# A transformer block on eight cores: activation tables, the first stage's order, and warming products

**Profiler page.** One profiled execution on the slowest core, in us unless ns is written; L12 is line 12 of the kernel. 1 busy time (PEld: TensorE's weight loads), 2 busy tenths in 40 slices (PEclk: granted clock), 3 DMA queues, 4 the chain that ended last, 5 costly groups with the idle time before them and its releaser, 6 DMA issues.

```text
span 121.6 us, 2445 instructions; the slowest of 8 cores (119.8 to 121.6 us)
## 1 busy us (share of the span) xinstructions
PE 107.5 (88%) x921; PEld 84.2 (69%) x921; DVE 83.0 (68%) x194; ACT 72.0 (59%) x116; POOL 71.9 (59%) x61
## 2 busy tenths in 40 slices
PE   0099989999999997999996999959969999999990
PEld 0099865768898885676664677758447788988870
DVE  2799415899766836797875675796894899990022
ACT  2980747597196799999699599997452000302000
POOL 8995034489999799229699999989970000000000
PEclk9999999999999999999999999999985999999999
DMA  3999999999997999994394919597300000000011
GB/s 88 157 310 310 323 327 325 246 288 257 297 300 156 275 324 247 325 320 160 63 238 122 243 36 317 66 317 224 122 3 0 0 5 0 0 0 0 0 43 43
DMA packets 13255, 20.92 MB, mean 172 GB/s; under 512 B 1542, under 2 KB 4870, under 8 KB 13244
## 3 DMA queue, kind: packets, MB, share of 16 engines
q1 hardware_dynamic: 13088, 20.62, 59.9%
q10 hardware_dynamic: 156, 0.14, 0.4%
HBM read 20.50 MB, written 0.26 MB: 171 GB/s over the span
## 4 chain that ended last, share of the span: by engine, by line
PE 78%; DVE 11%; ACT 5%; issue 4%; ACTq 1%
PE ps L1536 10%; PE ps L362 9%; PE ps L364 9%; PE ps L363 9%; PE ps L1219 7%; PE ps L1298 5%; PE ps L1358 3%; PE ps L1328 3%; PE ps L1391 3%; PE ps L1119 3%; PE ps L1198 3%; DVE w_lo L978 2%; PE ps L1138 2%; PE ps L1142 2%; PE ps L1180 2%
## 5 line engine op out<-in xcount | busy, mean ns | idle before, releaser
L488 POOL TENSOR_TENSOR wq_lo<-wq_raw,wq_hi 128x512 fp32r<-128x512 f32 x10 | 15.1, 1524 | 9.7 <-ACT wq_hi L602 9.7
L362 PE MATMUL ps<-wq_hi,h_lo 128*128 128x512 f32 x36 | 15.6, 434 | 0.1
L364 PE MATMUL ps<-wq_hi,h_hi 128*128 128x512 f32 x36 | 14.2, 394 | 0.0
L1219 PE MATMUL ps<-silu_pad 128*128 128x128 f32 x46 | 8.7, 369 | 6.1 <-DVE silu_pad L793 6.1
L363 PE MATMUL ps<-wq_lo,h_hi 128*128 128x512 f32 x36 | 14.1, 391 | 0.0
L1219 PEld LDWEIGHTS ps<-silu_pad 128*128 128x128 f32 x46 | 8.2, 277 | 6.5 <-DVE silu_pad L793 6.1
L1536 PE MATMUL ps<-w,hid_t 128*128 128x256 f32 x56 | 12.4, 379 | 0.0
L697 ACT ACTIVATE probs<-ps 128x512 f32<-128x512 f32 (+1 forms) x16 | 11.0, 703 | 2.0 <-PE ps L1334 1.9
L1536 PEld LDWEIGHTS ps<-w,hid_t 128*128 128x128 f32 x56 | 10.5, 190 | 1.3
L939 DVE CUSTOM_DVE_ANT_0 masked<-ps,mask_late 128x512 bf16<-128x512 f32 x16 | 10.7, 688 | 0.6 <-PE ps L1298 0.5
L743 ACT ACTIVATE hid_t<-ps 128x512 f32<-128x512 f32 (+1 forms) x4 | 2.1, 543 | 14.9 <-PE ps L1522 14.9
(11 more groups left out here) (164 smaller groups left out, 274.2 us busy)
## 6 DMA issues: line engine op xcount, KB each, us to landing
wm<-in_wmod SPq DMA_DIRECT2D x4, 1024.0 KB, 8.4
w<-in_w1t SPq DMA_DIRECT2D x3, 1024.0 KB, 7.0
w<-in_w2t SPq DMA_DIRECT2D x3, 1024.0 KB, 6.5
wm<-in_wmod SPq DMA_DIRECT2D x4, 512.0 KB, 9.0
wq_raw<-in_qkv_w SPq DMA_DIRECT2D x2, 1024.0 KB, 12.3
xk<-in_x_keys SPq DMA_DIRECT2D x4, 256.0 KB, 5.1
wq_raw<-in_qkv_w SPq DMA_DIRECT2D x4, 256.0 KB, 9.0
ow<-in_out_w SPq DMA_DIRECT2D x1, 1024.0 KB, 10.8
```

Of the source, the lines that this page charges most:

```text
L362: eng.matmul(out_ap, l_lo, r_hi, start=k == 0, stop=False, skip_group_check=True)
L364: mm = eng.matmul(out_ap, l_hi, r_hi, start=False, stop=k == len(lhs) - 1, skip_group_check=True)
L488: pool.tensor_tensor(wq_lo[:, n, k, :], wq_raw[:, n, k, :], wq_hi[:, n, k, :].bitcast(F32), ALU.subtract).then_inc(s_wql_pool, 1)
L1219: pe.matmul(ps[:, bank, 0:KB * STRIP], silu_cols, silu_cols, start=True, stop=True)
```

**Timings so far.**

| | before |
|---|---|
| median of 3 runs | 124.2 us (123.08 to 124.23) |
| profiled execution, span of the slowest core (core 2) | 121.6 us |
| spans of the eight cores | 119.8 to 121.6 us |
| mean granted TensorE clock of the cores | 0.984 to 1.000 |
| TensorE matmul busy | 107.5 us (88%) |
| VectorE, ScalarE, GpSimd busy | 83.0, 72.0, 71.9 us |
| x tile, issue to landing | 5.1 us |
| first block of the modulation weights, issue to landing (median of 4) | 9.0 us |
| longest wait of TensorE: for silu, at the start | 6.1 us |

**Task.**

```python
mod = (silu(c) @ wmod).reshape(2, 6, 1, 512)
sa, ca, ga, sb, cb, gb = (mod[:, i] for i in range(6))
ga = (2 * (ga >= 0) - 1) * maximum(abs(ga), 0.25)      # gb likewise
h = layernorm(x) * (1 + ca) + sa                       # x: 2 x 512 x 512
x = x + ga * attention(h, qkv_w, qkv_b, out_w, out_b)  # 32 heads of 16, rotary, causal softmax
h = layernorm(x) * (1 + cb) + sb
x = x + gb * ffn(h)
# layernorm(x) = (x - mean) / sqrt(var + 1e-5)
# ffn: inter = h @ c1.T @ c2.T (rank 16, 1792 units); in each block of 32 units only the
# one with the largest inter is kept: relu(h @ w1[idx]) @ w2[idx]
```

**Modification.** ScalarE loads one table set by hand that has the logarithm and the exponential, and no table is loaded after it. The square root becomes exp(-0.5 ln(v + eps)), two activations instead of one, and the reciprocal on VectorE goes. In the first stage the statistics and roots are taken in two halves, ScalarE normalizes tiles 0 and 1 and VectorE tiles 2 and 3, the later half of block 0 is transposed into another bank so that its first half can be modulated after two tiles, the bias parts and the cleared `qt2` move to GpSimd, the cleared `c2_raw` to ScalarE, and loads 2 and 3 of `wm` go ahead of key weights 1 and 2. The warming products take a constant set at the start and wait for nothing else, and there are 5 more behind the first variances. Nine products that nothing reads stand between attention and feed-forward.

```diff
@@ -49,7 +49,11 @@
 DONE = {j: t + 1 for j, t in STEPS.items()}
 WARM = 18
+WARM_BEHIND_MOMENTS = 5
 EPS = 1e-5
+LOG_SCALE = 2.0 ** -40
+ROOT_SHIFT = -20.0 * float(np.log(2.0))
 MASK = -66504.0
 FAR = -1.0e30
 LOWEST = -3.0e38
@@ -200,6 +203,12 @@
         ps_all = ps[:, :, :].rearrange("p b n -> p (b n)")
         BANK_WARM = 4
+        BANK_LATE_H = 6
+        def lnt_bank(k, late):
+            return BANK_LATE_H if k == 0 and late else k
         BANKS_MOD = [7, 5, 7, 5, 7, 5, 6, 3]
         BANK_T2, BANK_B = 3, 4
@@ -218,7 +227,7 @@
         KQ_UNITS = TB + 1
         PARTS = {"k": 0, "q": 1, "v": 2}
-        NORM_DVE, NORM_ACT = [0, 1], [2, 3]
+        NORM_ACT, NORM_DVE = [0, 1], [2, 3]
         POOL_LOW = [(0, 0), (0, 1), (0, 2), (0, 3), (1, 0), (1, 1), (2, 0), (2, 1), (2, 2), (2, 3)]
         DVE_LOW = [(1, 2), (1, 3)]
@@ -393,9 +404,14 @@
             sp.dma_start(silu_c[:, 0, :], c_cols).then_inc(s_c, 16)
             for j in range(TB):
                 sp.dma_start(xk[:, j, :], x_keys[j * P:(j + 1) * P, :]).then_inc(s_x[j], 16)
-            for k in range(KB):
-                load_wm(k)
-                load_wk(k)
+            load_wm(0)
+            load_wk(0)
+            load_wm(1)
+            load_wm(2)
+            load_wk(1)
+            load_wm(3)
+            load_wk(2)
+            load_wk(3)
             load_wq(1, 0)
             sp.dma_start(rotary_sb[:, :, :], rotary).then_inc(s_rope_in, 16)
             sp.dma_start(halves_sb[:, :], halves).then_inc(s_halves, 16)
@@ -413,7 +429,7 @@
             sp.dma_start(outb_sb[:, :], out_b.partition_broadcast(P)).then_inc(s_xo, 16)
             sp.dma_start(c1_raw[:, :, :], c1.rearrange("(k p) n -> p k n", p=P)).then_inc(s_rank, 16)
-            sp.wait_ge(s_pads, PADS)
+            sp.wait_ge(s_c2_clear, 1)
             for strip in range(3):
                 sp.dma_start(c2_raw[strip * STRIP:strip * STRIP + RANK, :], c2t).then_inc(s_rank, 16)
@@ -461,12 +477,11 @@
             pool.memset(silu_pad[:, :, :], 0.0).then_inc(s_pads, 1)
-            link(pool.memset(kc[:, :, :, 2, :], 0.0))
+            link(pool.memset(kc[:, :, :, 2, :].bitcast(F32), 0.0))
             pool.memset(kc[:, :, :, 2, 0:1], -1.0).then_inc(s_pads, 1)
-            pool.memset(qc[:, :, 2, :], 0.0).then_inc(s_pads, 1)
+            pool.memset(qc[:, :, 2, :].bitcast(F32), 0.0).then_inc(s_pads, 1)
             link(pool.memset(v_sb[:, :, :, D:2 * D], 0.0))
             pool.memset(v_sb[:, :, :, D:D + 1], 1.0).then_inc(s_pads, 1)
-            pool.memset(c2_raw[:, :], 0.0).then_inc(s_pads, 1)
             pool.wait_ge(s_sel, 16)
             pool.tensor_copy(identb[:, :], identf).then_inc(s_casts, 1)
@@ -481,7 +496,15 @@
             pool.tensor_copy(part_rows[2 * STRIP:P, :, :], none.unsqueeze(2).to_broadcast([2 * STRIP, 3, P])
                              ).then_inc(s_rows, 1)
             pool.wait_ge(s_rows, 1)
-            pool.memset(max_cols[:, :, :], 0.0).then_inc(s_max_clear, 1)
+            pool.wait_ge(s_bias_in, 32)
+            pool.tensor_copy(bias_parts[:, :], bias_raw[:, :]).then_inc(s_bias_hi, 1)
+            second = slice(STRIP, 2 * STRIP)
+            pool.wait_ge(s_bias_hi, 1)
+            pool.tensor_tensor(bias_parts[second, :], bias_raw[second, :], bias_parts[second, :].bitcast(F32), ALU.subtract
+                               ).then_inc(s_bias, 1)
+            pool.wait_ge(s_bias, 1)
+            pool.memset(max_cols[:, :, :].bitcast(F32), 0.0).then_inc(s_max_clear, 1)
+            pool.memset(qt2[:, :, :, :, :].bitcast(F32), 0.0).then_inc(s_qt2, 1)
             def weights_low(n, k):
                 pool.wait_ge(s_wqh, n * KB + k + 1)
@@ -556,6 +579,7 @@
         @block.scalar
         def _(act):
+            act.preload_act_table_set("natural_log_exp_and_others")
             act.dma_start(selectors_sb[:, :], selectors).then_inc(s_sel, 16)
             act.wait_ge(s_bias_clear, 1)
             for strip in range(2):
@@ -564,15 +588,16 @@
             act.wait_ge(s_c, 16)
             act.activation(silu_c[:, 1, :], silu_c[:, 0, :], ACT.Exp, scale=-1.0).then_inc(s_silu_e, 1)
-            act.wait_ge(s_factors, 1)
-            act.activation(first_root[:, :], eps_sb[:, :], ACT.Sqrt)
             act.wait_ge(s_pads, 1)
-            zeros = silu_pad[:, 0, 1:2].unsqueeze(2).to_broadcast([P, PAIRS, 2 * ROWS])
-            act.activation(qt2[:, :, :, :, :].rearrange("p a u h q -> p a (u h q)"), zeros, ACT.Copy).then_inc(s_qt2, 1)
-            act.wait_ge(s_var, 1)
-            act.activation(moments[:, :, 2], moments[:, :, 1], ACT.Sqrt, bias=eps_sb[:, :]).then_inc(s_std, 1)
+            act.activation(c2_raw[:, :], silu_pad[:, 0, 1:2].to_broadcast([P, INTER]), ACT.Copy).then_inc(s_c2_clear, 1)
+            def first_inverse_roots(m, n):
+                act.wait_ge(s_factors, 1)
+                act.wait_ge(s_var, n)
+                act.activation(m[..., 2], m[..., 1], ACT.Ln, scale=LOG_SCALE, bias=root_consts[:, 0:1]).then_inc(s_log, 1)
+                act.wait_ge(s_log, n)
+                act.activation(m[..., 3], m[..., 2], ACT.Exp, scale=-0.5, bias=root_consts[:, 1:2]).then_inc(s_root, 1)
             def normalize(j):
                 act.wait_ge(s_shift, 1)
@@ -603,9 +628,9 @@
             def modulate(i):
                 k, rows = H_STEPS[i]
-                act.wait_ge(s_lnt, TB)
+                act.wait_ge(s_lnt, TB if rows.stop > S // 2 else TB // 2)
                 act.wait_ge(s_modout, k + 1)
-                act.activation(h32[:, k, rows], ps[:, k, rows], ACT.Identity, scale=modcol[:, CA, k:k + 1],
+                act.activation(h32[:, k, rows], ps[:, lnt_bank(k, rows.start > 0), rows], ACT.Identity, scale=modcol[:, CA, k:k + 1],
                                bias=modcol[:, SA, k:k + 1]).then_inc(s_h32[i], 1)
             def h_high(i):
@@ -613,13 +638,15 @@
                 act.wait_ge(s_h32[i], 1)
                 act.activation(h_hi[:, k, rows], h32[:, k, rows], ACT.Copy).then_inc(s_hhi, 1)
-            for j in NORM_ACT:
-                normalize(j)
+            first_inverse_roots(moments[:, 0:2, :], 1)
+            normalize(0)
+            first_inverse_roots(moments[:, 2:4, :], 2)
+            normalize(1)
             copy_mod_row(0)
             weights_high(0, 0)
             modulate(0)
+            h_high(0)
             copy_mod_row(1)
-            h_high(0)
             modulate(1)
             h_high(1)
             weights_high(0, 1)
@@ -714,8 +741,6 @@
                 if g == 0:
                     copy_max_row(0)
                     weigh(1, range(2, KB))
-                    act.activation(silu_c[:, 1, :], silu_c[:, 0, :], ACT.Exp, scale=-1.0)
                 if 2 <= g < len(C2_CUTS):
                     c2_high(g - 1)
                 if g >= QUADS - KB:
@@ -745,13 +770,10 @@
             w1_high(4)
             w1_high(5)
-            act.activation(moments[:, 1, 2:3], moments[:, 1, 1:2], ACT.Sqrt)
             for i in range(6, 13):
                 w1_high(i)
             copy_mod_row(STEPS[CB])
-            act.wait_ge(s_var, 2)
-            act.activation(moments[:, 0, 2:3], moments[:, 0, 1:2], ACT.Sqrt, bias=eps_sb[:, :]).then_inc(s_std, 1)
+            first_inverse_roots(moments[:, 0:1, :], 3)
             copy_mod_row(STEPS[GB])
             for i in range(13, KB * NP):
                 w1_high(i)
@@ -781,9 +803,10 @@
                 dve.wait_ge(s_dve, chain[0])
+            dve.memset(twos[:, :], 2.0).then_inc(s_warm, 1)
             dve.memset(bias_raw[:, :], 0.0).then_inc(s_bias_clear, 1)
-            dve.memset(eps_sb[:, :], EPS)
-            dve.memset(twos[:, :], 2.0)
+            dve.memset(root_consts[:, 0:1], EPS * LOG_SCALE)
+            dve.memset(root_consts[:, 1:2], ROOT_SHIFT)
             dve.memset(ones[:, :], 1.0).then_inc(s_factors, 1)
             dve.wait_ge(s_silu_e, 1)
@@ -792,19 +815,11 @@
             dve.wait_ge(s_pads, 1)
             dve.tensor_tensor(silu_pad[:, :, 0], silu_c[:, 0, :], silu_c[:, 3, :], ALU.mult).then_inc(s_silu, 1)
-            dve.wait_ge(s_bias_in, 32)
-            dve.tensor_copy(bias_parts[:, :], bias_raw[:, :]).then_inc(s_bias_hi, 1)
-            second = slice(STRIP, 2 * STRIP)
-            dve.wait_ge(s_bias_hi, 1)
-            dve.tensor_tensor(bias_parts[second, :], bias_raw[second, :], bias_parts[second, :].bitcast(F32), ALU.subtract
-                              ).then_inc(s_bias, 1)
             def inverse_roots(m, n):
-                mean, var, std, r, r2, minus_half = (m[..., c] for c in range(6))
-                dve.tensor_scalar(minus_half, var, EPS, -0.5, ALU.add, ALU.mult)
-                dve.wait_ge(s_std, n)
-                link(dve.reciprocal(r, std))
+                var, r, r2, minus_half = (m[..., c] for c in (1, 3, 2, 5))
+                link(dve.tensor_scalar(minus_half, var, EPS, -0.5, ALU.add, ALU.mult))
+                dve.wait_ge(s_root, n)
                 if m.shape[1] == 1:
```

(60 more changed lines are left out.)

**Outcome.** New time over old: 0.985, so faster.

| | before | changed |
|---|---|---|
| median of all 20 runs each | 124.18 us (122.55 to 125.25) | 124.81 us (121.09 to 126.55) |
| ratio to before, over the six fastest runs of the changed kernel | 1 | 0.985 (0.981 to 0.990) |
| profiled execution, its time | span 121.6 us | 124.37 us, span 122.6 us |
| spans of the other cores in it | 119.8 to 120.9 us | 117.6 to 119.1 us |

The two rows differ because 14 of the 20 runs of the changed kernel took over 1.5% longer than its fastest, and the ratio leaves those out; the median of the other six is 121.5 us. In 11 of the 20 a core had a mean granted clock under 0.96; the nine without such a core have a median of 122.3 us. So the kernel is 1.5% faster where no core falls that far, and no faster as a median of all runs.

The account below looks back on a forecast made before the run. It took the late first projection, with TensorE busy nearly all the time from there to about 76 us, and the half-clock stretch behind the second norm as what matters: 124.2 - 3.0 - 0.6 = 120.6 us, range 118.7 to 122.7.

Parts of the forecast that it names:

- First projection product at 15.3 us, 3.4 us earlier: First stage: with statistics of two tiles at once, the first projection product moves from 18.76 us to 15.3 us.
- 3.0 us to last: Of the 3.4 us earlier start, about 3.0 us was expected to last, since TensorE is nearly always busy until about 76 us.
- The late products hold the clock but delay the transposes by about 1 us, a gain of 0.6 us: Between attention and feed-forward: 1.7 us lost to the clock, less about 1 us transpose delay and 0.15 us for an activation.
- The table loads removed were mostly off the path: ScalarE's removed table loads were taken as mostly off the path; the sum gave them no term.
- The strongest way to slower: thin use of TensorE from 9 to 15 us drops the clock, about 126 us: Half clock over the first 9 us of projection costs some 4.5 us; late products delay without holding; slower over 1%: 0.06.

**Why the prediction came out as it did.**

**The outcome and its cause.** The changed kernel is 1.5% faster (0.985, 0.981 to 0.990) in the six of its 20 runs that lie within 1.5% of its fastest, and 124.8 against 124.2 us as a median of all 20. The main cause that the median shows no gain is a fall of TensorE's clock that the reordered start makes possible. Two gains make the 1.5%. With only the nine late products added, the kernel before came to 0.990 (0.986 to 0.994); with only the first stage's change it came to 0.989 (0.980 to 0.997); the product, 0.979, lies between the 0.985 of the first measurement and the 0.973 of a repeat on another chip. What eats the gain in most runs is the fall at the start: TensorE stands idle once or twice, for 0.3 to 2.6 us each, between 6 and 13 us. In 11 of 20 runs, and in 5 of 8 of the repeat, some core then had a mean clock under 0.96; on the profiled core it stood at 0.50 (1.2 GHz) for some 13 us, the first projection product came at 19.0 us instead of 15.7 to 16.5, and the span was 3.5 to 5.0 us longer than the others.

With three more products in each warming group, and nothing else altered, no core's mean clock was under 0.984 in 6 runs and the median of all was 121.05 us; on the same chip, with the shorter groups and without the late products, 3 of 4 runs had a core under 0.96. With the longer groups and the old roots none was under 0.982 in 6 runs, on the chip of the repeat. With the old start and the late products there was none under 0.986 in 10 runs. Of the 28 runs of the kernel before that stood beside the experiments 3 had a core under 0.96, two of them with all four cores of one die at 0.83 to 0.86. So it is shown that the thin use of TensorE at the start lets the clock fall. Why one core falls and another with the same idle time doesn't is open. One observation bears on it: in three executions (the changed kernel, its repeat, and the one without the late products) the core whose first 18 warming products took the least time, 5.62, 5.69 and 5.62 us, fell at about 11 us, while two further cores, with 6.84 and 6.52 us, fell later. No run tested that. In the first of these executions the same 18 products took from 5.62 us on core 1 to 6.92 us on core 7, where the five behind them took 1.38 us on both. The Trainium skill, "TensorE: Matmul & The Clock Gate", section "What's actually happening", says that the number of products which run cold at a kernel's start varies from run to run of one kernel; the trace agrees in so far as the time of the first products varies between the cores of one run.

**"First projection product at 15.3 us, 3.4 us earlier" and "3.0 us to last": the failed step, by size.** The direction was right; the product came 2.2 to 3.0 us earlier on the seven cores with full clock. The prediction had the two variances at 7.3 us and the first tile normalized near 9.8 us; on core 2 they were there at 8.01 and 11.09 us. The second x tile was only there at 7.03 us, and the statistics of tile 2, which stand ahead of the root chain in VectorE's list, had to wait for their own tile until 8.54 us, so the chain went on at 9.15 us though both activations had ended at 8.74 us. Of the span, a core that keeps its clock throughout gained somewhat less than 3.0 us: from a median of 119.8 us it went to 117.2 us with the first stage's change alone, and with the whole change to 118.1 us in the first measurement and 117.5 us in the repeat.

The kernel's time gained less again, because it is that of the slowest of eight cores: the first stage's change alone brought 0.989, 1.4 us, where 3.0 were forecast. The slowest cores of the three runs behind that ratio took 119.7 to 120.9 us with a mean clock of 0.955 to 0.971 (0.914 in the fourth run), while the fastest cores beside them took 116.9 to 117.5 us. With the late products and more warming there was still a core at 0.984 to 0.986 in four of six runs, with spans up to 119.9 us. One place where that remains is the end of attention; windows of core 3 of the changed kernel:

```profile
74.00:76.00 2.00, 0.88 (x6) 0.44 (x6) 2.00 (x2) 2.00 (x5) 2.00 (x3) 1.00 0.93 324
76.00:78.00 2.00, 1.57 (x36) 1.53 (x37) 1.78 (x6) 2.00 (x5) 2.00 (x2) 0.89 0.46 178
78.00:79.00 1.00, 1.00 (x5) 0.92 (x5) 1.00 (x1) 0.71 (x2) 1.00 (x2) 0.50 0.75 154
```

and what its TensorE waited for there:

```profile
PE ps L1386 <- issue: 1.9, 2, 1.6
```

(The row gives the total wait in us, the number of waits and the longest.) The products of probabilities and values stood still for 1.6 us for nothing that the profile shows, and the clock was at half until about 81 us. The wait does not always bring the fall: core 7 of the same execution waited 1.8 us there, and cores 1 and 6 of the kernel before 1.5 us, all with the clock at 1.00. Its cause was not tried.

**"The late products hold the clock but delay the transposes by about 1 us, a gain of 0.6 us": half right.** They hold the clock: 1.00 from 88 to 95 us, where the kernel before had 0.69, 0.50 and 0.68 from 90 to 94.5 us. The delay is real on some cores and is mostly made up behind them. Added alone, they moved the first transposes of the second norm from 88.5 to 88.8 us to between 89.1 and 90.1 us on five of eight cores. But the first projection product behind these came at 92.1 to 92.8 us on all eight, against 92.1 us on the two cores of before that had kept their clock and 92.7 to 93.9 us on the other six. With the new first stage, a core with full clock had its first transposes at 86.4 us with and without them. Alone they gave 0.990, 1.2 us, twice the forecast. The step that was off is the 1.0 us charged for the delay.

**"The table loads removed were mostly off the path": borne out on cores that keep their clock.** With the old roots and their loads put back (and more warming), the loads stood in idle time and such cores took 117.4 us, against 117.5 us with the hand-loaded set; the kernel's time was at 0.983 (0.978 to 0.989) against 0.977 (0.970 to 0.984), which leaves a cost of some 0.8 us neither shown nor excluded. But the logarithm and the exponential need the hand-loaded set: without it the kernel took 131.96 us, 10 us more, with six loads of 1.28 us between the variances and the roots and the clock fallen on all cores. The Trainium skill, "ScalarE: Activation LUTs", section "Table sets: the hidden batching unit", counts one load for a logarithm followed by an exponential, as one set has both; the trace agrees with that for the set loaded by hand, and shows a load before each of the two where loads are automatic.

**"The strongest way to slower: thin use of TensorE from 9 to 15 us drops the clock, about 126 us": it happened.** The mechanism and the price (4.5 us; 3.5 to 5.0 us measured) were right, and only the part on the late products was not: they held the clock. The prediction gave slower by over 1% a chance of 0.06; 11 of 20 runs had a core under 0.96, and took 124.4 to 126.6 us, near the 126 us of this rival. That stretch with little work for TensorE stood in the prediction's own sum, and it was not asked there how often one of eight cores would fall.

**The total.** 120.6 us were forecast, with a range of 118.7 to 122.7 us. The 121.5 us of the six fastest runs lie in it; the 124.8 us of all 20 do not. The start's term was too large (3.0 forecast, 1.4 us measured alone) and the late one too small (0.6 against 1.2 us); that these errors partly cancel is luck.

**What to carry to other kernels.**

When a stage is reordered so that its critical chain is shorter, count what is left for TensorE in between, and on all cores. A constant-fed warming product costs nothing where TensorE would have waited anyway, and little on the cores where it would not. Six more of them at the start took the median of all runs from 124.8 or 123.3 us to 121.05 us (on different chips), more than the whole change had brought. With eight cores and one time, a fall of the clock that hits each core seldom (20 of 160 core spans) hits the kernel often (11 of 20 runs), so judge such a change by all its runs and the cores' clocks beside the ratio. A pair of functions that shares a table set gains nothing until that set is the one loaded.

**What the runs showed of the hardware.**

- Idle gaps of TensorE of 1.2 us, twice within 4 us, were followed by half clock (from about 11 to 24 us) on core 1 and not on cores 0 and 5 of the same execution.
- A load of an activation table took 1.28 us, and the activation behind it began 0.02 us after its end (load 7.93 to 9.21, activation at 9.23 us). The Trainium skill, "ScalarE: Activation LUTs", section "What ACT_TABLE_LOAD costs", adds a drain of 1380 ns for every switch; by that, load and drain would take 2.66 us. Here the measurement decides: 1.30 us from the start of the load to the activation.
- A wait of 1.6 us with no releaser in the profile, at the end of attention, was followed by half clock for some 3 us on core 3; a wait of 1.8 us at the same place on core 7 of the same execution was not.
